# The head of a transformer block on one core rebuilt: norms, softmax shifts and the staging of the first queries

## The edit

- **Loads.** SP loads the tokens of chunk 0, the weights of queries, keys and values, chunk 1, the rest of the weights, and then chunks 2 and 3.
- **Constants.** POOL writes no ones into `k_aug`; SP copies them from `ones_pp`, and zeros from a new tile into the lower shift rows of chunk 0. `head_sel` becomes 240 columns wide. The constants from `future` on come behind the squares.
- **TensorE** runs 14 and 4 extra products into a bank that nobody reads, before and behind the transposes of the weights. Queries and keys of all chunks come first, then norms, then logits and values in turn.
- **First parts.** ScalarE writes the first bf16 part straight from PSUM (`first_part`), one instruction a side and chunk. VectorE takes product plus bias minus first part from PSUM (`remainder`, one instruction), and takes or leaves to ScalarE the second part.
- **Squares** are made by POOL from the first bf16 parts, eight products of 128x512.
- **Norms.** A product per tile of 128 tokens lays the norms of 8 tiles and 16 heads on 128 partitions. One `reduce_max` takes all tile maxima (`most`); TensorE turns them into one row; four maxima of 256 numbers on one partition give the running maximum (`key_row`); the flag comes from that row; two small products turn it back into a column, by which ScalarE scales the root. The reduction over partitions on POOL goes.
- **First shifts.** Four transfers, two issued by SP and two by ACT, bring the shifts of chunk 0 from SBUF to `q_aug` without DRAM. POOL stages the shifts of chunk 1.
- **Pieces.** Three in place of two: chunk 0, chunk 1, chunks 2 and 3. Chunk 1 is stored and staged ahead of the flag. The store of `xn` to DRAM comes behind the staging of chunks 2 and 3.
- VectorE adds the bias to the values after the shift; the copy of the first group's values comes ahead of the flag, and so does the wait for it.

```diff
-    PIECES = [(0, N), (N, T)]
+    PIECES = [(0, N), (N, 2 * N), (2 * N, T)]
...
+        def first_shifts(queue, p):
+            for a in reversed(range(2)):
+                h = 2 * p + a
+                queue.dma_start(q_aug[HALF * a + ROWS:HALF * a + ROWS + 1, p, chunk(0)],
+                                shift[h:h + H * (TPC - 1) + 1:H, 0, :]).then_inc(s_stage_q[0], 16)
...
         def _(sp):
+            store_both(0, 0)
+            store_both(1, 0)
+            store_both(0, 1)
+            store_both(0, 2)
+            store_both(1, 1)
+            store_both(1, 2)
+            sp.wait_ge(s_dram[0], 16 * N_PIECE_DMAS)
             stage_products(sp, 0, chunk(0), s_stage_q[0])
             stage_k(sp, 0, chunk(0), s_stage_k[0])
+            sp.wait_ge(s_shift, 1)
+            first_shifts(sp, 1)
...
+            stage_products(sp, 0, chunk(1), s_stage_q[1])
+            stage_k(sp, 0, chunk(1), s_stage_k[1])
+            for part in range(3):
+                store_both(2, part)
...
         def _(pool):
-            pool.memset(k_aug[:, :, :], 1.0).then_inc(s_const, 1)
+            for c in range(NC):
+                for side in range(2):
+                    pool.wait_ge(s_cast[side][c], 1)
+                    own = parts[:, side, 0, chunk(c)]
+                    pool.tensor_tensor(sq[:, side, chunk(c)], own, own, ALU.mult).then_inc(s_sq, 1)
+            pool.wait_ge(s_xn, NC)
...
         def _(act):
             deviation(0)
+            act.wait_ge(s_wt_ps, 1)
+            act.activation(wT[:, :, :], flat(0).rearrange("p (i c) -> p i c", i=4), ACT.Copy).then_inc(s_wt, 1)
+            act.activation(cwT[:, :], flat(1)[:, 0:E], ACT.Copy).then_inc(s_wt, 1)
+            copy_xnT(0)
             deviation(1)
             deviation(2)
             deviation(3)
+            act.wait_ge(s_bias, 48)
+            act.wait_ge(s_qkv_ps, 1)
+            first_part(0, 0)
...
         def _(dve):
+            dve.wait_ge(s_norm, 2 * NC)
+            dve.reduce_max(most[:, :, :], flat(7).rearrange("p (s i t) -> p s i t", s=2, i=2), AX.X)
+            remainder(3, 0)
...
+            dve.wait_ge(s_mb, 2)
+            dve.tensor_scalar(shift[:, :, :], bound[:, :, :], -1.02, None, ALU.mult).then_inc(s_shift, 1)
             for c in range(NC):
                 value_rows(c)
+            group_values(0)
             dve.wait_ge(s_flag, 1)
             loose = dve.value_load(flag[0:1, 0:1], min_val=0, max_val=1)
...
         def _(pe):
+            for i in range(WARM):
+                pe.matmul(flat(6)[:, 0:P], ident[:, :], ident[:, :], start=True, stop=True)
             pe.wait_ge(s_w, 48)
```

More of the change, by code:

```diff
@@ new lines, in _ @@
+            for a in range(2):
+                sp.dma_start(q_aug[HALF * a + ROWS + 1:HALF * a + KR, :, chunk(0)],
+                             zeros[0:NSH - 1, :].unsqueeze(1).broadcast_to([NSH - 1, HG // 2, N]))\
+                  .then_inc(s_stage_q[0], 16)
+                sp.dma_start(k_aug[SHIFTS[a], :, :].rearrange("r p (m t) -> r (p m) t", t=P),
+                             ones_pp[0:NSH, :].unsqueeze(1).broadcast_to([NSH, HG // 2 * NT, P]))\
+                  .then_inc(s_ones, 16)
@@ new lines, in _ @@
+            first_part(2, 0)
+            first_part(2, 1)
+            act.wait_ge(s_qkv_ps, 4)
+            first_part(3, 0)
+            first_part(3, 1)
+            second_part(2, 0)
+            second_part(2, 1)
+            second_part(3, 0)
+            act.wait_ge(s_norm, 2 * NC)
+            act.wait_ge(s_keycol, 1)
+            for i in range(2):
+                act.activation(bound[:, i, :], flat(7)[:, (2 + i) * P:(3 + i) * P], ACT.Sqrt,
+                               scale=key_col[:, i:i + 1]).then_inc(s_mb, 1)
@@ new lines, in second_part, with third_part @@
+            def second_part(c, side):
+                dve.wait_ge(s_rem[side][c], 1)
+                dve.tensor_copy(parts[:, side, 1, chunk(c)], (kT, qT)[side][:, chunk(c)])\
+                   .then_inc(s_cast[side][c], 1)
+            def third_part(side, a, b):
+                for c in range(a // N, b // N):
+                    dve.wait_ge(s_cast[side][c], 2)
+                dve.tensor_tensor(parts[:, side, 2, a:b], (kT, qT)[side][:, a:b], parts[:, side, 1, a:b],
+                                  ALU.subtract).then_inc(s_cast[side][b // N - 1], 1)
@@ new lines, in _ @@
+            moments(0)
+            layernorm(0)
+            moments(1)
+            moments(2)
+            layernorm(1)
+            moments(3)
+            layernorm(2)
+            layernorm(3)
+            dve.wait_ge(s_bias, 48)
+            remainder(0, 0)
+            remainder(0, 1)
+            second_part(0, 0)
+            remainder(1, 0)
+            remainder(1, 1)
+            second_part(0, 1)
+            third_part(0, *PIECES[0])
+            third_part(1, *PIECES[0])
+            remainder(2, 0)
@@ L1164, in _, with logits @@
+            def logits(c):
+                for n in range(TPC * c, TPC * (c + 1)):
+                    last = pe.matmul(flat(6)[:, n * E:(n + 1) * E], xnT[:, n * P:(n + 1) * P], cwT[:, :],
+                                     start=True, stop=True)
+                if c == NC - 1:
+                    last.then_inc(s_logit, 1)
+            for i in range(WARM_2):
+                pe.matmul(flat(6)[:, 0:P], ident[:, :], ident[:, :], start=True, stop=True)
             transpose_xn(0)
             pe.wait_ge(s_wt, 2)
-            for c in range(NC):
-                qkv(c)
-                if c == 0:
-                    transpose_xn(1)
-                if c >= 1:
-                    norms(c - 1)
-                if c + 2 < NC:
-                    transpose_xn(c + 2)
@@ L1174, in _ @@
-            norms(NC - 1)
-            pe.wait_ge(s_mm, NC)
-            for n in range(NT):
-                last = pe.matmul(flat(6)[:, n * E:(n + 1) * E], xnT[:, n * P:(n + 1) * P], cwT[:, :],
-                                 start=True, stop=True)
-            last.then_inc(s_logit, 1)
-            pe.wait_ge(s_k, NC)
-            pe.wait_ge(s_q, NC)
+            queries_and_keys(0)
+            transpose_xn(1)
+            transpose_xn(2)
+            queries_and_keys(1)
+            transpose_xn(3)
@@ new lines, in _ @@
+            queries_and_keys(2)
+            queries_and_keys(3)
+            pe.wait_ge(s_const, 3)
+            norms(0)
+            norms(1)
+            norms(2)
+            norms(3)
+            logits(0)
+            pe.wait_ge(s_rem[0][2], 1)
+            pe.wait_ge(s_rem[1][2], 1)
+            pe.wait_ge(s_cols, 1)
+            for side in range(2):
+                for i in range(2):
+                    last = pe.transpose(flat(0)[0:1, (2 * side + i) * P:(2 * side + i + 1) * P],
+                                        most[:, side, i:i + 1], ident[:, :])
@@ new lines, in _ @@
+            last.then_inc(s_rows, 1)
+            value_products(0)
+            logits(1)
+            pe.wait_ge(s_rem[0][3], 1)
+            pe.wait_ge(s_keyrow, 1)
+            for i in range(2):
+                last = pe.matmul(flat(4)[:, i:i + 1],
+                                 key_row[:, 0, PRE + NB * i:PRE + NB * (i + 1), :].rearrange("o n h -> o (n h)"),
+                                 ident[0:1, 0:1], start=True, stop=True)
+            last.then_inc(s_keycol_ps, 1)
+            value_products(1)
```

398 lines of the change are left out of this document (181 added, 217 removed).

## The computation

```python
xn = layernorm(x)                                   # x: (1, 2048, 128)
q, k, v = split(xn @ W_attn.T + b_attn)             # 16 heads of 8
att = softmax(where(causal, q @ k.T / sqrt(8), -inf))
attn = (att @ v) @ W_proj.T + b_proj
probs = softmax(xn @ choice_w.T)                    # (2048, 8)
G, I = top_k(probs.T, 512)                          # each expert picks 512 tokens
mlp = silu(xn[I] @ w1) @ w2
out = x + attn + zeros.at[I].add(G * mlp)
```

## The kernel as it stood

| | |
|---|---|
| runs | 351.24, 351.40, 352.75 us, median 351.4 us |
| profiled execution | 350.45 us, span of its instructions 348.5 us |
| PE busy | 304.0 us (87%) |
| ACT busy | 288.6 us (83%) |
| DVE busy | 186.7 us (54%) |
| POOL busy | 123.2 us (35%) |
| granted TensorE clock, mean | 0.963 of full speed |

### One profiled run, no edit

The page is one execution under the profiler, slowest core; times in us unless marked ns, Lnnn a source line. Parts: engine busy times, 40 slices in busy tenths (PEclk is TensorE's granted clock), DMA queues, the critical chain, the costliest instruction groups (busy, mean ns, idle before and its releaser), DMA issues.

```text
span 348.5 us, 6205 instructions
## 1 busy us (share of the span) xinstructions
PE 304.0 (87%) x2430; PEld 104.1 (30%) x2430; DVE 186.7 (54%) x406; ACT 288.6 (83%) x328; POOL 123.2 (35%) x122
## 2 busy tenths in 40 slices
PE   0885859888899899996999899999999999999983
PEld 0452712211212332231133332323133141423262
DVE  5939974776867879640316453261236443433054
ACT  1197757889999999995998889898999989899920
POOL 8420200750000000038748667384827015242500
PEclk9999557999999999998999999999999999999999
DMA  6036269488101211014334524143434204050319
GB/s 181 0 115 187 66 210 372 137 209 104 56 23 48 87 46 56 3 39 116 106 105 70 153 40 92 23 71 95 67 89 81 73 30 66 6 91 0 32 40 264
DMA packets 35745, 31.78 MB, mean 91 GB/s; under 512 B 3704, under 2 KB 30544, under 8 KB 35712
## 3 DMA queue, kind: packets, MB, share of 16 engines
q1 hardware_dynamic: 27248, 24.00, 21.7%
q0 software_dynamic: 8464, 7.35, 14.0%
HBM read 14.36 MB, written 16.97 MB: 90 GB/s over the span
## 4 chain that ended last, share of the span: by engine, by line
PE 53%; DVE 17%; ACT 14%; issue 8%; DMA 5%; POOL 1%; SPq 1%; ACTq 0%; DVEq 0%
PE bank L1234 25%; PE bank L1216 13%; ACT probs L743 11%; PE bank L1290 5%; DVE probs L1057 4%; PE bank L1283 3%; PE bank L1178 2%; DVE passed L942 1%; POOL parts L627 1%; DVE y_acc L1078 1%; DMA xn<-total_dram 1%; PE bank L1276 1%; DVE above L954 1%; PE bank L1142 1%; DVE xn L776 1%
## 5 line engine op out<-in xcount | busy, mean ns | idle before, releaser
L743 ACT ACTIVATE probs<-bank 128x1024 f32<-128x1024 f32 x272 | 255.5, 1062 | 22.7 <-PE bank L1216 21.9
L1234 PE MATMUL bank<-probs,v_grp 128*32 128x512 f32 (+3 forms) x1280 | 149.8, 550 | 9.8 <-DVE probs L1057 9.0
L1216 PE MATMUL bank<-q_aug,k_aug 51*128 51x512 bf16 (+3 forms) x640 | 89.0, 357 | 3.1 <-ACT probs L743 2.0
L652 POOL DMA_INDIRECT total_dram<-m_space,token x32 | 52.0, 1626 | 69.4 <-DVE m_space L1043 62.1
L1057 DVE TENSOR_TENSOR probs<-probs,causal 128x512 f32<-128x512 f32 (+1 forms) x80 | 45.1, 586 | 41.8 <-ACT probs L743 41.8
L627 POOL DMA_INDIRECT parts<-xn_dram,token x32 | 32.8, 1026 | 86.3 <-DVE gate L1024 76.8
L1216 PEld LDWEIGHTS bank<-q_aug,k_aug 51*128 51x128 bf16 x640 | 22.2, 94 | 117.2 <-ACT probs L743 91.5
L1234 PEld LDWEIGHTS bank<-probs,v_grp 128*32 128x32 f32 x1280 | 27.2, 109 | 61.2 <-issue 31.8
L1033 DVE COPY m_space<-bank 128x512 f32<-128x512 f32 x16 | 11.0, 689 | 27.2 <-PE bank L1283 27.2
L1043 DVE TENSOR_TENSOR m_space<-bank,gate 128x512 f32<-128x512 f32 x8 | 5.5, 689 | 30.4 <-PE bank L1290 30.4
L1078 DVE COPY y_acc<-bank 128x512 f32<-128x512 f32 x16 | 11.0, 690 | 18.6 <-PE bank L1234 18.6
(11 more groups left out here) (133 smaller groups left out, 212.9 us busy)
## 6 DMA issues: line engine op xcount, KB each, us to landing
y_dram<-y_acc SPq DMA_DIRECT2D x16, 256.0 KB, 2.4
q_aug<-product_dram SPq DMA_DIRECT2D x32, 96.0 KB
k_aug<-product_dram SPq DMA_DIRECT2D x32, 96.0 KB, 2.2
w_x<-in_L_ffn_w_dram POOLq DMA_DIRECT2D x16, 128.0 KB, 2.8
product_dram<-parts SPq DMA_DIRECT2D x4, 384.0 KB, 3.0
product_dram<-parts SPq DMA_DIRECT2D x6, 256.0 KB, 3.2
product_dram<-parts SPq DMA_DIRECT2D x2, 768.0 KB, 4.8
x_sb<-in_L_attn_x_dram SPq DMA_DIRECT2D x4, 256.0 KB, 3.9
```

Source lines behind the costliest of these rows:

```text
L652: pool.indirect_dma_start(total_dram, bass.IndirectOffsetOnAxis(ap=token[:, e, t:t + 1], axis=0), y_exp[:, e % 2, t, :], None, compute_op= ...
L743: act.activation(dst, src, ACT.Exp, scale=SCALE).then_inc(s_exp, 1)
L1216: last = pe.matmul(scores[(NU * g + u) % SB][:, a, at:at + width], k_aug[HEAD_ROWS[a], p, j * P:(j + 1) * P], q_aug[HEAD_ROWS[a], p, c * N ...
L1234: last = pe.matmul(acc[32 * h:32 * h + 32, first:first + width], v_grp[:, g % 2, j, h, :], probs[:, (NS * g + k) % PB, h, at:at + width], ...
```

## Measured

Faster: a run takes 1.6% less time than it did.

| | before | after |
|---|---|---|
| median | 351.51 us (20 runs, 350.33 to 353.28) | 347.76 us (20 runs, 343.26 to 353.22) |
| ratio after / before | | 0.9838, 95% interval 0.9812 to 0.9864 |
| profiled execution | 350.45 us, span 348.5 | 343.26 us, span 341.5 |
| granted clock, mean | 0.963 | 0.971 |

The comparison leaves out runs over 1.5% above the fastest of the same kernel, so its ratio (5.7 us, 4.8 to 6.6) is lower than that of the medians (3.75 us). The profiled execution is the fastest of the 20. Forecast: 343.2 in 339.5 to 349.5.

The account below looks back on a forecast made before the run. The prediction took the head before the main loop's first mask as the bound: 9.35 + 0.42 - 1.6 = 8.2 us gained, so 342.3 us profiled and 343.2 us against the median, range 339.5 to 349.5.

Parts of the forecast that it names:

- signs of being right: Tokens near 6.5 us, last square 25 to 26, squares' mean 1.2 to 1.5, shift near 31, mask 40 to 42.
- sign of being wrong: Squares at 2 us, mask past 45, clock under 1.00 between 25 and 34 us, scores awaiting `q_aug`, or slow first products.
- Start of the head: Tokens to first parts: normalised tokens at 6.5 us, queries and keys ready at 12.0 through extra products, first parts from 13.2.
- POOL beside VectorE: POOL's squares during VectorE's casts and subtractions: the last two slowed by 0.8 us each, 1.6 us charged.
- From norms to shift: Head, norms at 24.9 us to shift at 29.9; passes over 256 numbers on one partition at 0.3 to 0.4 us.
- VectorE's side of the mask: VectorE from shift to mask: values by 33.4 us, branch of 2.13, first mask at 39.8 before 1.6 us for POOL.
- TensorE's branch: Ahead of the first scores: bounded by 1.6 and 2.13 us, scores at 36.3, exponentials 1.4 us ahead of the mask.
- First mask: Start of the main loop: first mask at 39.8 in place of 49.15 us, 9.35 earlier, before 1.6 us for POOL.
- Rival 4: Start of the loop: the clock stays at 1.00, about 2 us more gained, 341.2 us; chance 0.08.
- Rival 2: Before the values: the clock falls at 25 to 28 us, gain only 1.5 to 4.9 us, about 348; chance 0.13.
- theory A: Put to the test in the experiments: POOL's squares hold up VectorE, whose chain sets the shift.
- Theory C: From the experiments: the clock, fallen at 27 to 28 us, returns at 31 in some executions, not before the loop in others.

Follow-up runs that it names:

- e10: The changed kernel without the eighteen extra products at the start: 345.55 us, ratio 0.9753.
- e8: The changed kernel with POOL squaring chunk 0 alone, all norms taken from it, and the flag's limit raised sixteen times: 342.11 us, ratio 0.9723.
- e9: The changed kernel with the two second parts of chunk 1 cast by ScalarE in place of VectorE: median 350.29 us, ratio 0.9743 from two runs.
- e2: The changed kernel without the exact-maxima code and the branches over it on SP, TensorE and VectorE: 344.51 us, ratio 0.9795.
- e3: The changed kernel with 24 extra products, which nobody reads, behind the last router logits: median 351.14 us.
- e7: The changed kernel with TensorE's jump ahead of its wait for the values, and extra products behind norm groups and first logits: 346.48 us, ratio 0.9853.
- e12: The changed kernel with SP's stores of chunks 2 and 3 held until TensorE's first scores: 348.40 us, ratio 0.9926.
- e1: The changed kernel run again unaltered: median 350.42 us.
- e6: The changed kernel with four extra products behind each norm group but the last and six behind the first logits: 347.81 us, ratio 0.9916.

## Review

### Why the prediction was right, and by how much it was not

The direction and the range held. The forecast of 343.2 is the profiled execution's time; it lies 2.6 us under the comparison's 345.8 and 4.6 under the median, and the 7.2 us of the profile are made up otherwise than the 8.2 of the sum. That it meets the profiled execution to 0.1 us is luck. Of its signs of being right, the first tokens, the last square and chunk 1's scores came true; the squares' mean (1.14), the shift (33.76), the first mask (44.30) and VectorE's branch (1.07) did not, and one sign of being wrong did come: the clock stood under 1.00 between 25 and 34 us.

1. *Start of the head: right.* Normalised tokens at 6.50 (6.5 foretold), first queries and keys ready at 12.60 (12.0), first parts from 13.29 (13.2). But the extra products, booked as the reason, cost more than they give: without them the maxima came 0.65 us earlier or more (e10).
2. *Squares and "POOL beside VectorE": the wrong engine at the end.* The working charged POOL 1.6 us and let it set the norms. The last norms were done at 26.41, next to its 24.9 + 1.6 = 26.5, but by luck: POOL's last four squares took 4.74 us, some 0.6 more than four at 1.04, and the rest came from first parts written to 23.44 (22.5 foretold). What it left out is that the squares hold up VectorE's SBUF-to-SBUF work, and `most` came at 27.45. Without the squares it came at 24.59 (e8), next to the working's figure without contention. The whole price is 2.9 us in the head, and some 3 us in the time at equal clock; 0.75 of it can be taken from VectorE alone (e9).
3. *From norms to shift: undersized.* Passes over 256 numbers on one partition take 0.41 us, the upper end of the 0.3 to 0.4, and there are seven; from `most` to the end of the shift it was 6.3 us (27.45 to 33.76), where 5.0 was booked.
4. *VectorE's side of the mask: 1.4 us late.* 39.8 + 1.6 = 41.4 foretold, ready at 42.82: 1 us from step 2 and 1.3 from step 3, less 1.06 from a shorter branch; the rest is small steps.
5. *TensorE's branch: the step that failed.* "Bounded by 1.6 us and 2.13", with 1.4 us of cover. It took 5.5 us. Both bounds were branches of other engines. In the trace of before TensorE's own lay beneath its logits: they ran on to 43.57, 3.4 us behind the flag, and the first scores followed without a pause (43.59). Here the jump stands behind the wait for the values, the last of which VectorE wrote at 37.02, and the logits ended at 37.09. Past its cover it cost 1.47 us at the mask.
6. *First mask*: 4.85 us earlier in place of 9.35 - 1.6 = 7.75. The 2.9 us lacking are steps 4 and 5.
7. *Rival 4 came true in part*: the clock was back 8 us sooner, worth some 1.7 us, priced at 2. So the profile gained 6.35 us by the first search: 4.27 at the first product with the values (0.6 less than at the mask, since the masks now go at the pace of the exponentials), the 0.42 of chunk 1, and this. The last 0.8 of its 7.2 come later and were not traced.
8. *Rival 2 came true in some executions.* After the thin stretch of the norms the clock fell at 28 us, as its working said. Where it returned at 31, little was lost; where not, a chunk's logits cost 0.76 us more (0.88 was booked); that e2's profile, of a kernel without the branches, stands at the rival's figure is chance. The times go with the mean clock, and so the median lies above the profile. The executions part before the norms, within the first 15 us (e3); why is open.

Shown by e8: the price of the squares in the head; by e9: theory A, for 0.75 us of it. Shown by e2 and e7: what the pause is, and that VectorE's branch stands close behind it; that the pause is a fetch of instructions is argued from e12's queues. Theory C is borne out by the clock columns of after, e1, e2, e3 and e12, except that the executions part earlier than it says, and e6 did not turn it into time. A kernel with casts on ScalarE, no extra products and an early jump was not tried.

### What to carry to other kernels

Moving work, or a late wait, in front of a branch takes away what covered the branch: before moving it, find in the trace what each engine that branches still has to run while it reads the flag and jumps. When work goes to POOL, look for its price on VectorE's own SBUF-to-SBUF instructions too, not on POOL's alone. When the times of a kernel spread, set them against the mean granted clock and compare kernels at equal clock; extra products that are to keep the clock up cost time wherever real work queues behind them (e6, e10).

### What the runs showed of the hardware

- Beside a POOL product of two SBUF operands, a VectorE cast between SBUF tiles did not slow down by a factor: the two of 24.12 and 24.98 us ended at 25.06 and 26.24, each 0.29 us behind the end of a square (24.77 and 25.95), 0.42 being its time alone. It waited the square out. The other way round, the square of 22.29 took 1.49 us in place of some 1.04 behind a subtraction of VectorE's that ended at 22.87. The Trainium skill, SBUF — State Buffer, section Who interferes with whom, says that the port pair they share is an exclusive lock and the later one blocks; these rows agree., read as a POOL operation slowed by 1.85, fit it as well: it ended 0.33 us behind the VectorE comparison, 0.48 being its time alone.
- A jump of TensorE over code that isn't executed took 4.6 us with idle transfer engines, 4.9 to 6.35 beside stores. The Trainium skill, Runtime: NRT & Kernel Launch, section Instruction fetch mechanics, has a taken branch to a page that isn't loaded wait for a transfer of it; the packets of e12's queues agree, and the price is the trace's.
- Eighteen products that are thrown away halved the time of the next four (3.52 to 1.96 us), though the clock column read 1.00 in both. Where they ended sooner (4.77 to 5.21 us for the first fourteen), the column fell to 0.50 by 16 us and the products of the next chunk took 2.72 to 3.19 us in place of 1.88; where they took 5.66 to 6.14, they did not.
